# First attention: two copies moved from ScalarE to VectorE, the root on GpSimd, and features and tokens of two tiles at once

## The diff under test

ScalarE no longer copies the first half of the values (`oT`, half 0) nor the turned result (`xT`): VectorE does both, at the places the diff shows in its order. The reciprocal root of the variances, two guess steps and nine Newton steps on VectorE, becomes one power of -0.5 on GpSimd, behind two new semaphores. Both token tiles' features (64 columns each) are turned by one transpose, and the tokens come from one product of 512 columns with a weight tile that holds the token weights twice, block by block, zero elsewhere; the set-up fills it by two DMAs.

```diff
@@ -208,6 +208,7 @@
         idf_ready, trig_in, trig_out, ln_out, feats_zero, feats_ready, feats_out = (
             sem("idf_ready"), sem("trig_in"), sem("trig_out"), sem("ln_out"), sem("feats_zero"),
             sem("feats_ready"), sem("feats_out"))
+        both_zero, both_in = sem("both_zero"), sem("both_in")
 
 
         NM = NCONST + 1
@@ -255,11 +256,17 @@
                 sp.dma_start(G.mu_k[:], mu_k.rearrange("(t p) -> p t", p=P), allow_slow_non_contiguous=True).then_inc(small_in, 16)
                 sp.dma_start(G.w_score[:], w_score.partition_broadcast(P)).then_inc(small_in, 16)
 
+                sp.wait_ge(bias_in, 16)
+                sp.wait_ge(act_ev, 1)
+                sp.wait_ge(both_zero, 1)
+                for kt in range(KT):
+                    sp.dma_start(G.tok_both[64 * kt:64 * kt + RAW + 1, kt], G.tok_wT[:]).then_inc(both_in, 16)
+
                 sp.wait_ge(feats_ready, 1)
                 sp.dma_start(G.feats.rearrange("b p x -> p b x"),
                              feats[:].rearrange("p (b k) f -> p b (k f)", k=KT)).then_inc(feats_out, 16)
                 sp.wait_ge(feats_out, 16)
-                sp.wait_ge(bias_in, 16)
+                sp.wait_ge(both_in, 16 * KT)
 
             @block.gpsimd
             def _(pool):
@@ -277,6 +284,7 @@
                 g.tensor_copy(G.identb[:], G.ident[:]).then_inc(const_ready, 1)
 
                 g.memset(feats[:], 0.0).then_inc(feats_zero, 1)
+                g.memset(G.tok_both[:], 0.0).then_inc(both_zero, 1)
 
                 steps.after(g.memset(G.causal[:], 0.0))
                 where(G.causal[:], [[1, P]], 0, -1, ALU.is_ge, MASKED)
@@ -503,7 +511,7 @@
             return own.enter_context(nc.sbuf_tensor("a0_" + name, shape, dt))
 
         feat = tmp("feat", [P, 2, KT * 64])
-        featT = tmp("featT", [RAW + 1, KT, P])
+        featT = tmp("featT", [P, P])
         h0 = tmp("h0", [P, 2, KT, D])
         h1 = tmp("h1", [P, 2, KT, D])
         xv = tmp("xv", [P, 2, KT, H, 32])
@@ -516,6 +524,7 @@
         x2 = tmp("x2", [P, 2, KT, D])
         xT = tmp("xT", [P, 2, DH, T])
         norm = Norm(tmp, 2)
+        power = tmp("power", [P, 2 * KT])
         largest = tmp("largest", [P, NB])
         amax = tmp("amax", [P, 2])
         psS = own.enter_context(nc.psum_tensor("a0ps_scores", [P, 4, 512], F32))
@@ -528,7 +537,8 @@
             "feat_in0", "feat_in1", "featT_turned", "featT_ready", "h0_summed", "h0_ready", "xv_ready", "hi_ready",
             "parts_ready", "qk_turned", "qk_ready", "scored", "exp_ready", "valued", "oT_ready",
             "back_turned", "back_used", "h1_ready", "x2_ready", "xT_turned", "xT_ready", "h1_out0", "h1_out1",
-            "xT_out0", "xT_out1", "dve_step", "dve_waited", "pe_waited", "pool_waited", "h1_begun", "init", "x2_seen", "amax_ready")}
+            "xT_out0", "xT_out1", "dve_step", "dve_waited", "pe_waited", "pool_waited", "h1_begun", "init", "x2_seen", "amax_ready",
+            "var_ready", "root_ready")}
         G4, PR = 4, 8
 
         with nc.Block() as block:
@@ -564,9 +574,11 @@
                 g = nc.gpsimd
                 g.memset(xv[:].rearrange("p s k h d -> p (s k h) d")[:, :, HD:32], 0.0).then_inc(S["init"], 1)
                 pool.wait_ge(S["init"], 1)
+                g.memset(power[:], -0.5).then_inc(S["init"], 1)
+                pool.wait_ge(S["init"], 2)
                 g.memset(xv[:].rearrange("p s k h d -> p (s k h) d")[:, :, HD:HD + 1], 1.0).then_inc(S["init"], 1)
 
-                def body(at):
+                def h1_copied(at):
 
                     wait(pool, S["h0_ready"], at.count(1, 1))
                     wait(pool, S["x2_ready"], at.count(1, -1))
@@ -575,11 +587,28 @@
                     pool.sem_inc(S["pool_waited"], 1)
                     g.tensor_copy(h1[:, at.slot], h0[:, at.slot]).then_inc(S["h1_begun"], 1)
 
-                over_batches(pool, body, 3, 1)
+                def roots(n, i0, i1):
+
+                    wait(pool, S["var_ready"], n)
+                    c = slice(i0 * KT, i1 * KT)
+                    g.tensor_tensor(norm.y[:, c], norm.var[:, c], power[:, c], ALU.pow).then_inc(S["root_ready"], 1)
+
+                def body(at):
+                    has_this = at.j is not None or at.off < NB
+                    has_second = at.j is not None or at.off + 2 < NB
+                    has_last = at.j is not None or at.off > 0
+                    if has_this:
+                        h1_copied(at)
+                    roots(at.count(1, 3), 0 if has_last else 1, 2 if has_second else 1)
+
+                roots(1, 1, 2)
+                roots(2, 1, 2)
+                over_batches(pool, body, 3, 2)
+                body(At(NB))
 
                 pool.wait_ge(S["amax_ready"], 1)
                 g.partition_all_reduce(G.scale[:, 0:1], amax[:, 0:1], P, RMAX).then_inc(S["init"], 1)
-                pool.wait_ge(S["init"], 3)
+                pool.wait_ge(S["init"], 4)
 
             @block.tensor
             def _(pe):
@@ -592,15 +621,11 @@
                     wait(pe, S["h0_ready"], at.count(1))
 
                     pe.sem_inc(S["pe_waited"], 1)
-                    for kt in range(KT):
-                        ins = turn(psB[0:RAW + 1, kt, 0:P], feat[:, at.slot, kt * 64:kt * 64 + RAW + 1], G.ident[:])
-                    ins.then_inc(S["featT_turned"], 1)
+                    turn(psB[:, 0, 0:P], feat[:, at.slot, :], G.ident[:]).then_inc(S["featT_turned"], 1)
 
                 def tokens(at):
                     wait(pe, S["featT_ready"], at.count(1, 1))
-                    for kt in range(KT):
-                        ins = mm(psB[:, kt, :], featT[:, kt, :], G.tok_wT[:], start=True, stop=True)
-                    ins.then_inc(S["h0_summed"], 1)
+                    mm(flat(psB[:]), featT[:], flat(G.tok_both[:]), start=True, stop=True).then_inc(S["h0_summed"], 1)
 
                 def turned(at, g):
 
@@ -711,7 +736,7 @@
                     wait(act, S["featT_turned"], at.count(1, 1))
 
                     wait(act, S["h0_summed"], at.count(1))
-                    a.copy(featT[:], psB[0:RAW + 1, :, 0:P]).then_inc(S["featT_ready"], 1)
+                    a.copy(featT[:], psB[:, 0, 0:P]).then_inc(S["featT_ready"], 1)
 
                 def h0_copied(at):
                     wait(act, S["h0_summed"], at.count(1, 1))
@@ -745,11 +770,6 @@
                     wait(act, S["valued"], at.count(G4, 2 * half + 2))
                     wait(act, S["back_turned"], at.count(2, half))
                     a.copy(oT[:], psO[:]).then_inc(S["oT_ready"], 1)
-
-                def xT_copied(at):
-                    wait(act, S["xT_turned"], at.count(1, 1))
-                    wait(act, S[f"xT_out{at.slot}"], at.half(16))
-                    a.copy(xT[:, at.slot], psB[:]).then_inc(S["xT_ready"], 1)
 
                 def body(at):
                     has_next = at.j is not None or at.off + 1 < NB
@@ -767,9 +787,6 @@
                     exps(at, 2)
                     if has_next:
                         qk_copied(at.plus(1), 0)
-                    oT_copied(at, 0)
-                    if at.j is not None or at.off > 1:
-                        xT_copied(at.plus(-2))
                     exps(at, 3)
                     if has_next:
                         qk_copied(at.plus(1), 1)
@@ -786,8 +803,6 @@
                 qk_copied(At(0), 1)
                 over_batches(act, body, 3, 3)
                 oT_copied(At(NB - 1), 1)
-                xT_copied(At(NB - 2))
-                xT_copied(At(NB - 1))
 
             @block.vector
             def _(dve):
@@ -809,6 +824,17 @@
                     steps.go(v.tensor_copy(swapped[:, :, 1], part[:, :, 0]))
                     steps.after(v.tensor_tensor(part[:, :, 1], src, part[:, :, 0], ALU.subtract))
                     v.tensor_copy(swapped[:, :, 0], part[:, :, 1]).then_inc(S["parts_ready"], 1)
+
+                def oT_copied(at, half):
+
+                    wait(dve, S["valued"], at.count(G4, 2 * half + 2))
+                    wait(dve, S["back_turned"], at.count(2, half))
+                    v.tensor_copy(oT[:], psO[:]).then_inc(S["oT_ready"], 1)
+
+                def variances(i0, i1):
+
+                    c = slice(i0 * KT, i1 * KT)
+                    v.tensor_scalar(norm.var[:, c], norm.aggr[:, c, 1], EPS, None, ALU.add).then_inc(S["var_ready"], 1)
 
                 def added(at, half):
 
@@ -828,6 +854,11 @@
                     else:
                         ins.then_inc(S["h1_ready"], 1)
 
+                def xT_copied(at):
+                    wait(dve, S["xT_turned"], at.count(1, 1))
+                    wait(dve, S[f"xT_out{at.slot}"], at.half(16))
+                    v.tensor_copy(xT[:, at.slot], psB[:]).then_inc(S["xT_ready"], 1)
+
                 def norm1(at):
                     wait(dve, S["xT_turned"], at.count(1, -1))
                     norm.apply(v, 0, h1[:, at.slot], [x2[:, at.slot, kt, :] for kt in range(KT)]).then_inc(S["x2_ready"], 1)
@@ -844,6 +875,7 @@
```

(16 more changed lines are left out.)

## The computation

```python
out = jnp.einsum('bsf,df->bsd', raw, W) + b            # raw: 56 features of a token
h = out * mask
# attention on layernorm(h)
qkv = x.reshape(B, S, H, hd).transpose(0, 2, 1, 3)
q = k = v = qkv
w = jnp.einsum('bhqd,bhkd->bhqk', q, k) / jnp.sqrt(hd)
w = softmax(where(causal, w, mask_value))
out = jnp.einsum('bhqk,bhkd->bhqd', w, v)
h = h + out.transpose(0, 2, 1, 3).reshape(B, S, D)
h = h + ffn(layernorm(h))                              # and a second layer, later stages
```

## The kernel as it stood

| | |
|---|---|
| time, median of 3 | 3700.27 us |
| profiled execution, its own time | 3695.46 us |
| its span | 3693.5 us |
| busy over the span: TensorE, VectorE, ScalarE, GpSimd | 86%, 79%, 58%, 11% |
| busy in 400 to 600 us, in the first attention | 182.06, 151.34, 176.69, 11.60 us of 200 |
| granted TensorE clock in 400 to 600 us | 1.00 |

### Profiler output for the unedited kernel

One profiled execution on the slowest core, in us unless ns is written; L12 is line 12 of the kernel. 1 busy time (PEld: TensorE's weight loads), 2 busy tenths in 40 slices (PEclk: granted clock), 3 DMA queues, 4 the chain that ended last, 5 costly groups with the idle time before them and its releaser, 6 DMA issues. The chain is left out here.

```text
span 3693.5 us, 105390 instructions
## 1 busy us (share of the span) xinstructions
PE 3166.3 (86%) x38291; PEld 2517.2 (68%) x38291; DVE 2930.9 (79%) x6133; ACT 2130.8 (58%) x3298; POOL 422.2 (11%) x281
## 2 busy tenths in 40 slices
PE   1799999997999888788789999996399999999998
PEld 1456565655887677576667777775277777777776
DVE  8577777777666999888879999997887777777775
ACT  1688888887555777678734444443144444444443
POOL 1000000000000677300000000000011111111111
PEclk6899999999999999999999999998699999999999
DMA  1111111111676888788856666664133323333231
GB/s 62 58 45 51 45 51 45 51 45 57 239 255 244 298 321 320 277 322 321 305 197 223 213 223 210 224 212 157 55 99 105 105 89 104 105 104 96 96 105 55
DMA packets 191592, 571.60 MB, mean 155 GB/s; under 512 B 21793, under 2 KB 60066, under 8 KB 191394
## 3 DMA queue, kind: packets, MB, share of 16 engines
q1 hardware_dynamic: 191394, 568.55, 44.1%
HBM read 278.01 MB, written 290.46 MB: 154 GB/s over the span
## 5 line engine op out<-in xcount | busy, mean ns | idle before, releaser
L741 ACT ACTIVATE a_e<-a0ps_scores 128x768 f32<-128x768 f32 x512 | 386.6, 807 | 64.1 <-PE a0ps_scores L628 60.0
L1978 DVE RECIPROCAL b_rec<-bps_sums 128x512 f32<-128x512 f32 x64 | 214.9, 3358 | 126.7 <-issue 119.2
L896 PE MATMUL pps_ps<-p_xhl,w_upT_hi 128*128 128x256 f16 x1536 | 257.1, 274 | 64.0 <-DVE p_xhl L911 63.8
L896 PE MATMUL sps_ps<-s_xhl,w_upT_hi 128*128 128x256 f16 x1536 | 257.2, 274 | 59.6 <-DVE s_xhl L911 59.6
L1347 PE MATMUL dps_down<-w_downT_hi,d_ohl 128*128 128x256 f16 x1536 | 263.6, 274 | 14.8 <-DVE d_ohl L1473 14.8
L896 PE MATMUL gps<-g_xhl,w_gateT_hi 128*128 128x256 f16 x1536 | 256.3, 275 | 13.6 <-DVE g_xhl L911 13.6
L1136 POOL TENSOR_TENSOR s_gs<-s_gi,s_sq 128x1536 int32<-128x1536 int32 x64 | 221.2, 3456 | 104.1 <-DVE s_sq L1115 104.1
L643 PE MATMUL a0ps_values<-a_e,a_xv 128*32 128x256 f32 (+1 forms) x4096 | 220.6, 333 | 0.2 <-ACT a_e L741 0.2
L896 PEld LDWEIGHTS pps_ps<-p_xhl,w_upT_hi 128*128 128x128 f16 x1536 | 145.6, 98 | 98.0 <-ACT p_ui L1209 49.1
L896 PE MATMUL gps<-g_xhl,w_gateT_lo 128*128 128x256 f16 x768 | 210.8, 274 | 0.0
L1347 PE MATMUL dps_down<-w_downT_lo,d_ohl 128*128 128x256 f16 x768 | 210.3, 274 | 0.0
(11 more groups left out here) (273 smaller groups left out, 8480.7 us busy)
## 6 DMA issues: line engine op xcount, KB each, us to landing
gate_dram<-g_gate SPq DMA_DIRECT2D x64, 768.0 KB, 3.6
s_gate<-gate_dram SPq DMA_DIRECT2D x64, 768.0 KB, 4.9
gated_dram<-s_gs SPq DMA_DIRECT2D x64, 768.0 KB, 3.6
p_gs<-gated_dram SPq DMA_DIRECT2D x64, 768.0 KB, 5.3
prod_dram<-p_prod SPq DMA_DIRECT2D x64, 768.0 KB, 3.7
d_prod<-prod_dram SPq DMA_DIRECT2D x64, 768.0 KB, 5.8
kv_dram<-d_kv SPq DMA_DIRECT2D x64, 768.0 KB, 3.7
b_kv<-kv_dram SPq DMA_DIRECT2D x64, 768.0 KB, 5.5
```

Of the source, the lines that this page charges most:

```text
L741: a.activation(e[:, n % 4], psS[:, 2 * pr:2 * pr + 2, 0:384], ACT.Exp, scale=ATT_SCALE).then_inc(S["exp_ready"], 1)
L896: ins = mm(out[:, t], w[:, dh, t * P:(t + 1) * P], x[:, dh, :], start=n == 0, stop=n == 3 * DH - 1)
L1978: steps.after(v.reciprocal(rec[:], psD[:]))
```

## On the chip

New time over old: 1.008, so slower.

The kernel became slower: 3726.27 us (median of 4 runs, 3723.66 to 3731.38) against 3697.57 us for the kernel before in the same comparison; the ratio is 1.008, 95% interval 1.0062 to 1.0097. Of the engines only GpSimd is busy longer (483.1 us, before 422.2), and it is far from full.

What follows compares the result with a forecast made beforehand. No engine is full; a ring of waits through TensorE and VectorE sets the batch. The turn of the features 0.87 us later, less 0.35 us on TensorE: 0.5 us more, some 32 us over 62 batches; 3730 us, 3690 to 3758.

Steps and rivals of the forecast that it cites:

- VectorE's side of the ring: From TensorE's turning back through VectorE's variances, power, norm1 and xT copy: the turn of the features starts 0.87 us later.
- TensorE's side: From the turn of the features to the next turning back: one transpose and one product fewer give back some 0.35 us.
- The sum: Per batch in the attention stage: 0.5 us more, some 32 us over 62 batches in the steady state.
- The strongest case for the other side: At the turn of the features: no wait for xT, 0.35 us saved per batch, about 3678 us; chance of faster 0.17.

## Review

### Why the prediction was right

**The forecast was slower, 3730 us; measured were 3726.27 us.** The main cause is where the copy of xT was put in VectorE's order. The bank that xT leaves is the one into which TensorE turns the next features, and TensorE works in a fixed order, so it stands until the bank is free. ScalarE had freed it some 1.7 us ahead of need (512.42 against 514.16 in the trace before); VectorE frees it behind the variances, the power and norm1, after TensorE has reached the turn. Between 200 and 900 us TensorE's matmuls stood idle for 22.5 us ahead of 54 such turns. With that one copy put back on ScalarE the kernel took 3692.89 us instead of 3726.27; with the copy left on VectorE, but moved ahead of the wait for the root, it took 3686.01, and in both the idle time of the matmuls ahead of the turns is 0.0. The second run shows that it is the place, not VectorE's work as such.

**VectorE's side of the ring: right.** The prediction took a batch as a ring of waits: the end of TensorE's turning back releases VectorE, VectorE's chain up to the copy of xT releases the turn of the features, and from there TensorE works on to the next turning back. For the first part, from the end of the turning back to the turn of the features, the forecast was 7.40 us (507.55 to 514.95). The trace after has 7.37 and 7.54 in two batches in a row, with the power at 1.01 us (estimated 1.1 with its handovers; 1.21 from the end of the variances at 515.83 to norm1 at 517.04) and the copy at 0.683 (estimated 0.65). On ScalarE the same copy took 0.586 us. The Trainium skill, Perfetto Trace Analysis, Optimizing Scalar/DVE Operations, gives VectorE a larger fixed cost than ScalarE for an access to PSUM (about 125 ns against 51); the trace agrees in direction, with 0.10 us between the two copies, though copies of one size do not show how much of that is fixed.

**TensorE's side: the direction right, the size off.** The forecast was that one transpose and one product instead of two give back 0.35 us, which would leave 5.45 us from the turn of the features to the end of the next turning back. TensorE's program is a loop over two batches, and its jump back lies behind the turn of the features, so only every second batch passes it in this stretch. Without the jump the stretch measured 5.30 us, a gain of 0.50 on the 5.80 of the kernel before. With the jump it measured 5.87. The term left out is the jump. In the kernel before TensorE had no wait just ahead of it, and the two kinds of batch differ by 0.08 us; after the change it waits for xT exactly there, and they differ by 0.56. With TensorE's loop made four batches long, one batch in four was long (13.25 us) instead of one in two.

**The sum.** The forecast batch was 12.33 + 0.5 = 12.83 us; the measured mean is 13.03, which is 0.66 more than the mean before (12.37) and not 0.5. Over the 62 batches of the forecast that would be 41 us. The stage grew by 35.5 us (the next one begins at 958.5 instead of 923.0) against 32 forecast, since only some 58 batches recur in this way and the first four intervals, while the loop fills, became 2.35 us shorter together (44.65 to 42.30). The whole kernel grew by less, 28.7 us, since in the profiled execution all later stages together were 7.1 us shorter (3721.9 - 958.5 = 2763.4 against 3693.5 - 923.0 = 2770.5). The change doesn't touch them; in the runs with an edit that leaves TensorE's loop at two batches that rest varies between 2763.5 and 2772.5 us, and what moves it was not tried. So the closeness of 3730 to 3726 is in part luck: a loss per batch that was put too low and a rest that came out shorter cancel.

**The strongest case for the other side did not come.** It was that power and copy are quick enough for the turn of the features not to wait, with 3678 us. Something near it came with both copies put back on ScalarE: no wait for xT, 3669.6 us. There the joined turn and product and the power on GpSimd are together worth about 29 us against the kernel before. The move of the oT copy costs little while xT waits (with it alone put back, 3721.91 us, and the next stage begins 2.1 us earlier). It costs once xT is out of the way: the turning back then waits 0.27 us for it, and with xT on ScalarE the step from oT on VectorE to oT on ScalarE is worth 23 us (3692.89 to 3669.6).

### What to carry to other kernels

When a copy that frees a shared bank is moved to another engine, ask when that engine reaches it, not how busy it is: follow the ring from the last thing that the new engine waits for, through all that stands ahead of the copy, to the instruction that waits for the bank. Fill an engine's wait for another one (here 1.2 us for the root) with the work that others wait for, and leave what nobody waits for behind it. A part that pays can be hidden by one that costs, so time the parts of a joint change one by one.

### What was not expected of the hardware

A wait just ahead of a loop's jump makes the jump dear. Here the exposed jump of TensorE's loop cost 0.57 us (5.87 against 5.30 from the turn of the features to the end of the turning back): 0.37 between the turn and the first scores, and another 0.12 in these scores (0.63 us instead of 0.51). It was not the same in every kernel: with two turns and two products, and the same wait, the two kinds of batch differ by 0.36 us (13.50 and 13.14), and where no such wait stands ahead of the jump by less than 0.1. The Trainium skill, Advanced Engine Details and Errata, Control Flow Timing, has about 51 ns for a branch and 108 ns for a compare and branch; the trace shows more than these together, and what the rest consists of was not measured.

A longer program can cost in a stage that it does not belong to. With TensorE's attention loop twice as long, the last stage, whose program is the same, took 1048.1 us instead of 991.6. Of the 56.5 us more, 30.3 are 13 new waits of TensorE, 2.3 us each in the mean; and the busy time of its 15344 matmuls grew by 27.7 us, at a mean granted clock of 0.96 instead of 0.98 of its upper level, 2.4 GHz. Why the waits appear stays open. The Trainium skill, Advanced Engine Details and Errata, ISA Cache, gives an instruction cache of 32 KB, 128 KB on TensorE, in lines of 16 KB, and says that there are only two lines; no run here shows whether that is the reason.
